# Graph attention: gathers that leave out rows of edges outside the tile's window

### What is the reference?

```python
Q = (x @ Wq).reshape(N, H, d)            # N = 6250, H = 8, d = 64
K = (x @ Wk).reshape(N, H, d)
V = (x @ Wv).reshape(N, H, d)
score = jnp.einsum('ehd,ehd->eh', K[src], Q[dst]) * scale
score = jnp.exp(jnp.clip(score, -5.0, 5.0))[..., None]
msg = V[src] * score
wV = jax.ops.segment_sum(msg, dst, num_segments=N)
Z = jax.ops.segment_sum(score, dst, num_segments=N)
return (wV / (Z + 1e-06)).reshape(N, D)
```

### What does the change do?

Where `dst_in_window` is below 0 or above 63, 8192 or more is added to the row number of the edge; K and V have 6272 rows. The gather is given the bound 6271 and told not to take a larger index as an error, but to leave out that row: what stood in the ring stays there. Such an edge still meets a row of zeros in the one-hot matrix. The tables cost four more operations of VectorE in the setup.

```diff
+    SKIPPED = 1 << (NB * P).bit_length()
...
                     in_offset=bass.IndirectOffsetOnAxis(ap=gather_rows[:, 2 * it.r + t:2 * it.r + t + 1], axis=0),
+                    bounds_check=NB * P - 1, oob_is_err=False,
                 ).then_inc(kv_gathered[it.r], 16)
...
-                nc.vector.tensor_copy(rows_of[:, low:high], bank[:, 4 + h, 0:high - low])
+                last = nc.vector.tensor_copy(chunk_of[:, low:high], bank[:, 4 + h, 0:high - low])
+            link(last)
+            link(nc.vector.tensor_scalar(block_f, dst_in_window[:, :], 0.0, float(SKIPPED), ALU.is_lt, ALU.mult))
+            link(nc.vector.tensor_tensor(chunk_of, chunk_of, block_f, ALU.add))
+            link(nc.vector.tensor_scalar(block_f, dst_in_window[:, :], float(WINDOW - 1), float(SKIPPED), ALU.is_gt, ALU.mult))
+            link(nc.vector.tensor_tensor(rows_of[:, :], chunk_of, block_f, ALU.add))
```

### What did one profiled run look like?

How to read it: one execution, slowest core, us unless ns; L and a number is a source line. 1 busy time by engine, 2 the same in 40 slices (tenths; PEclk the granted TensorE clock), 3 DMA queues, 4 the chain that set the end, 5 groups by cost and what they waited for, 6 DMA issues and landing times. The chain is left out here.

```text
span 3883.3 us, 74650 instructions
## 1 busy us (share of the span) xinstructions
PE 2879.7 (74%) x10652; PEld 1423.2 (37%) x10653; DVE 2744.2 (71%) x5100; ACT 1850.9 (48%) x7083; POOL 2303.2 (59%) x2824
## 2 busy tenths in 40 slices
PE   6847767777777777777888888888888888888660
PEld 4633434444444444443333333333333333333220
DVE  6554444444444444445889988889888988989889
ACT  2501111111111111114888888888888888888330
POOL 0145555555555555554777777777777777777525
PEclk9957777777777777778999999999999999999985
DMA  4413333333333333335888888888888888888628
GB/s 124 113 49 88 90 87 89 89 88 93 94 84 95 86 92 90 89 87 193 275 268 274 271 271 271 270 271 271 271 272 270 271 269 267 278 270 272 203 83 215
DMA packets 268498, 699.56 MB, mean 180 GB/s; under 512 B 41072, under 2 KB 89532, under 8 KB 267920
## 3 DMA queue, kind: packets, MB, share of 16 engines
q0 software_dynamic: 161792, 544.33, 44.3%
q1 hardware_dynamic: 106128, 150.31, 12.9%
HBM read 614.24 MB, written 80.24 MB: 179 GB/s over the span
## 5 line engine op out<-in xcount | busy, mean ns | idle before, releaser
L736 POOL DMA_INDIRECT arena<-xg_rows,gather_rows x880 | 836.8, 951 | 893.9 <-PE bank L1402 435.6
L903 ACT ACTIVATE arena<-arena 128x64 f32<-128x64 f32 x5104 | 1269.0, 334 | 15.1
L748 POOL DMA_INDIRECT arena<-kv_rows,gather_rows x928 | 900.7, 971 | 515.8 <-issue 454.4
L1436 PE MATMUL bank<-arena 128*128 x1856 | 931.3, 625 | 324.4 <-DVE arena L1224 221.3
L1176 DVE SCALAR_TENSOR_TENSOR arena<-arena,att,bank 128x128 f32<-128x128 f32 x880 | 304.5, 346 | 705.2 <-PE bank L1402 490.7
L1402 PE MATMUL bank<-arena 128*128 128x128 f32 x1760 | 439.1, 399 | 409.4 <-DVE arena L1176 361.1
L1224 DVE TENSOR_TENSOR arena<-arena,bank 128x1024 f32<-128x1024 f32 x464 | 564.8, 1217 | 201.0 <-DMA arena<-kv_rows,gather_rows 120.0
L1436 PEld LDWEIGHTS bank<-arena 128*128 128x128 f32 x1856 | 317.5, 191 | 759.5 <-issue 759.5
L1390 PE MATMUL bank<-arena 128*128 128x512 f32 x1176 | 558.7, 634 | 8.0 <-issue 7.2
L1230 DVE TENSOR_REDUCE arena<-arena 128x16 f32<-128x1024 f32 x464 | 561.3, 1210 | 0.1
L1402 PEld LDWEIGHTS bank<-arena 128*128 128x128 f32 x1760 | 344.6, 275 | 522.8 <-DVE arena L1176 450.0
(11 more groups left out here) (149 smaller groups left out, 1965.2 us busy)
## 6 DMA issues: line engine op xcount, KB each, us to landing
kv_rows<-arena SPq DMA_DIRECT2D x49, 512.0 KB, 2.9
arena<-in_x_dram SPq DMA_DIRECT2D x96, 256.0 KB, 2.7
arena<-kv_rows,gather_rows POOLq DMA_INDIRECT x928
arena<-xg_rows,gather_rows POOLq DMA_INDIRECT x880
x_rows<-arena SPq DMA_DIRECT2D x98, 128.0 KB
h_rows<-arena SPq DMA_DIRECT2D x98, 128.0 KB
q_rows<-arena SPq DMA_DIRECT2D x49, 256.0 KB, 3.4
arena<-q_rows SPq DMA_DIRECT2D x98, 128.0 KB
```

The costliest lines, as they stand in the source:

```text
L736: pool.indirect_dma_start(out=xg_in[:, 2 * it.r + t, :], out_offset=None, in_=xg_dram, in_offset=bass.IndirectOffsetOnAxis(ap=gather_rows[ ...
L748: pool.indirect_dma_start(out=kv_in[:, it.r % RING, t, :], out_offset=None, in_=kv_dram, in_offset=bass.IndirectOffsetOnAxis(ap=gather_row ...
L903: last = nc.scalar.activation(message[:, it.r % RING, t, h, 0:DH], kv_in[:, it.r % RING, t, D + h * DH:D + (h + 1) * DH], ACT.Copy, scale= ...
L1436: last = nc.tensor.matmul(bank[:, 2 * (it.r % 2) + t, :], onehotT[:, it.r % 2, t, :], q_ring[:, bass.ds(windows[t] % QR * D, D)], start=Tr ...
```

### How fast was the old version?

| | |
|---|---|
| median of 3 runs | 3882.43 us (3880.85 to 3885.43) |
| profiled execution, its own time | 3884.96 us |
| span in the profile | 3883.3 us |
| DVE busy | 2744.2 us (71%) |
| PE busy | 2879.7 us (74%) |
| POOL busy | 2303.2 us (59%) |
| ACT busy | 1850.9 us (48%) |
| gather queue (q0) | 161792 packet records, 544.33 MB, 44.3% of 16 engines |

### Did it help?

The kernel now needs 1.8% more time.

The kernel after takes 3951.33 us, median of 3 runs (3949.43 to 3956.61), against 3882.43 us: 68.9 us slower, ratio 1.0177, 95% interval 1.0157 to 1.0197. It lies 95 us above the predicted 3856 us and outside the range of 3815 to 3892 us.

What follows compares the result with a forecast made beforehand. The prediction took VectorE to set the pace of the attention stage, with idle time before its product left to shorten. From 3882.4 us it took 30 us for shorter waits and added 3.5 us for tables: about 3856 us, range 3815 to 3892.

Steps and rivals of the forecast that it cites:

- VectorE, busy 449.5 of 500 us, as the pace: Attention stage, about 1790 to 3650 us: VectorE sets the pace, each pair of tiles costing it one product of 1.2 us.
- The queue instructions of GpSimd: Gather instructions that GpSimd issues in the attention stage, 973 ns each, taken as unchanged by the bound.
- The rival that the prediction called the strongest: Bound check holds GpSimd longer in 928 gathers, making its chain the pace: about 3980 us, smaller toll 3900; slower 0.15.
- Fewer rows shorten the wait for landings: Idle time before VectorE's product in the attention stage: 10.5% fewer gathered rows save 35 to 50 us, net 30.
- 109.5 us: Part of the 189.6 us idle before VectorE's product in the attention stage that ended with gathered rows landing.
- The table operations: VectorE's setup chain: two comparisons and two additions over 928 columns, at 0.64 and 1.11 us each, 3.5 us more.

### Why was the prediction wrong?

- **Main cause.** The bound that the gathers check costs GpSimd time in each of 928 gathers, and GpSimd's sequence of clip, two gathers and message was already the pace of the attention stage. With the bound given and no row left out, the kernel took 3958.94 us against 3885.9 us (ratio 1.0186, 1.0167 to 1.0205): the whole loss. Each gather took 1019 instead of 971 ns, the idle time before the gathers grew by 36.5 us in all, and GpSimd's turn per pair went from 3.972 to 4.135 us, times 464 pairs 76 us. VectorE meanwhile was busy less, 1198.07 us in 1400 us of the stage instead of 1252.84.
- **The step that failed.** The prediction read VectorE, busy 449.5 of 500 us, as the pace, and GpSimd, busy 368 of 500 us, as an engine with room. GpSimd had none. Of a 3.97 us turn it spends 1.0 us in two gaps that the profile puts down to "issue", not to a wait for anything it shows, behind the clip (0.67 us) and between the two gathers (0.34 us), which do not count as busy; and it waited for VectorE only 10.2 and 6.7 us in 1400. With GpSimd scaling two heads instead of five, the kernel before fell from 3882.08 to 3791.31 us, and the kernel after to 3802.74 us: GpSimd now had slack, and the distance shrank from 69 to 11 us. How much of the 91 us is GpSimd's own time stays open, as VectorE's comparison, which overlaps GpSimd's message, fell from 523 to 295 ns as well. But VectorE's relief gave little where GpSimd's sequence stayed whole: with the bound set at half of the rows of K and V, so that about half of all edges were left out, VectorE's work fell by 0.19 us a pair beside the kernel with the bound alone, and the turn by 0.065 us.
- **The queue instructions of GpSimd were taken as unchanged.** They grew by 0.05 us each, and the gap ahead of the first of a pair by 0.08 us. The rival that the prediction called the strongest, given a small chance (slower: 0.15), named exactly this mechanism, with a toll of 0.25 us a gather, half of it exposed, for 3980 us and a smaller toll for about 3900 us. The turn grew by 0.141 us a pair in the kernel after, and all of it showed, not half. The sum for 3980 us does not come out either: half of 0.25 us on 928 gathers is 116 us, which on 3882.4 us gives 3998, or 4002 with the tables.
- **Fewer rows shorten the wait for landings, by 35 to 50 us, net 30.** (A third to a half of 109.5 us would be 36 to 55.) The share of rows was right: 12,534 of them left out, 51.3 MB. The gain was not: beside the kernel with the bound alone, the change is at 1.0177 times the kernel before against 1.0186, which the times can't tell apart; by the turns of 4.113 and 4.135 us it would be 10 us. With the bound at half of the rows the queue moved 275.28 MB instead of 493.04, gathers landed in 3.8 instead of 5.2 us, and the kernel took 3932.7 us, 0.5% less. The 109.5 us that ended with a landing were the mark of gathers that GpSimd issued late, not of transfers that were slow: with the bound at half of the rows, faster landings and a slower turn, that wait was 195.0 us in 1400, against 88.6 us in the kernel before.
- **The table operations.** Forecast 3.5 us, measured 3.54 us of durations; what follows started 4.7 us later, 0.9 us of which was there before the tables. Right in kind and in size.
- The Trainium skill, Perfetto Trace Analysis, section Identifying the Most-Contended Engine, takes the engine with the highest occupancy as the most contended one. The trace here does not agree: in the kernel before VectorE is at 0.90 and GpSimd at 0.74 of the stretch, and yet the bound, which lengthened GpSimd's turn by 0.163 us and no operation of VectorE by more than 2 ns, cost the whole 73 us.
- The Trainium skill, DMA: Bandwidth & Descriptors, section SWDGE vs HWDGE vs iDMA, says that a GpSimd core runs a program that computes the descriptors. The trace agrees as far as it shows it: the gather instruction takes 1019 ns with all rows moved, 1019 with 12,534 left out and 1020 with about half left out. The time goes with the instruction, not with the bytes.

Not settled: why the gap ahead of the first gather of a pair grows by 0.08 us, where the added register instruction takes 29 ns. Adding a known time to GpSimd in the kernel before was tried with a small fill, which overlapped with its neighbours and added only 0.007 us a pair; it shows nothing either way.

### What carries over to other kernels?

Judge an engine's room by its turn, not by its busy time: follow one iteration in its own timeline, and if each gap is "issue" and none ends with another engine, it may be the pace, at 74% busy as here. Then lengthen its turn by a known time and see whether all of it shows, as the bound alone did here. Taking work away is a weaker test: look whether another engine's instructions became shorter with it. Before an option is added to an instruction that such an engine issues twice in every iteration, measure the option with no effect (here the bound with every row inside); 0.05 us a gather and a slightly longer gap outweighed the 10% of rows left out. A consumer's wait for a landing shows slow transfers only if landings are late after their issue; otherwise look at what held the issue back.

### What did the runs show of the hardware?

- A row left out by the bound is not a packet less: the gather queue kept its 161,792 packets, and the packets under 512 B of all queues rose by 12,534, the number of rows left out. With the bound at half of the rows they rose from 41,072 to 106,822, by 65,750, while the gather queue moved 269.05 MB less.
- A bound costs the same whether it drops rows or not: a gather of 128 rows went from 971 to 1019 ns with none of its rows left out, to 1019 with 12,534 left out over 928 gathers and to 1020 with about half, plus one register instruction of 29 ns.
- An operation taken from GpSimd's sequence need not free its time: without the clip (0.225 us and a gap of 0.668 us) a gap of 0.852 us remained, in which, at 183 of some 360 pairs, the gather waited for GpSimd's own message.
- A fill of 128x1 recorded at 100 ns on average lengthened GpSimd's turn by 7 ns, from 3.972 to 3.979 us.
- VectorE's comparison of 128x128 took 0.28 us clear of GpSimd's message (44 records of the kernel before) and 0.56 us where the two overlapped (309 records). The message took 0.74 us on average without the comparison beside it and 0.79 with it.
